# Which PSUM bank each matmul unit gets in a two-layer transformer kernel: fixed rings against earliest emptied

### Which function is being tuned?

```python
mod = silu(c) @ ada_w + ada_b
sh_msa, sc_msa, g_msa, sh_mlp, sc_mlp, g_mlp = split(mod, 6)
h = layer_norm(x) * (1 + sc_msa) + sh_msa
q, k, v = heads(h @ W_qkv + b_qkv)
att = softmax(q @ k.T / sqrt(18))              # per head, 512 x 512
x = x + g_msa * ((att @ v) @ W_proj + b_proj)
h = layer_norm(x) * (1 + sc_mlp) + sh_mlp
x = x + g_mlp * (gelu(h @ W_fc1 + b_fc1) @ W_fc2 + b_fc2)
```

### What was edited?

Only the assignment of banks is changed; steps, instructions and their order on each engine stay. A unit now gets, out of its set of banks, the one that is emptied earliest in the order of the steps. EMPTIED_BY names the step that empties a unit; for s1, s2, sel, ada_row, ada_t and ada_gate it is their own step. Inside the attention s1 and mx keep banks 0, 1, 2 and pv keeps 5, while s2 and all linear units share 3, 4, 6, 7; outside it every unit can have any of the eight.

```diff
-S1_BANKS, S2_BANKS, PV_BANK, LIN_BANKS = (0, 1, 2), (3, 4), 5, (6, 7)
-WIDE_BANKS = (6, 7, 0, 1, 2, 3, 4)
+S1_BANKS, PV_BANKS, REST_BANKS = (0, 1, 2), (5,), (3, 4, 6, 7)
 BANK = {}
+EMPTIED_BY = {"v": "v_out", "qk": "qk_out", "fc1": "fc1_out", "mx": "mx_lo", "ot": "o_norm", "pv": "o_out", "proj": "x1", "fc2": "x2",
+              "tr": "mod", "tro": "tro_lo"}
 
 
 def bank_units():
-    had = [0] * NBANK
-    turn = {}
-
-    def add(ring, *unit):
-        n = turn.get(ring, 0)
-        turn[ring] = n + 1
-        b = ring[n % len(ring)]
+    had, emptied = [0] * NBANK, list(range(-NBANK, 0))
+    at = {s: n for n, s in enumerate(STEPS)}
+    inside = False
+
+    def add(unit, n, by):
+        own = {"s1": S1_BANKS, "mx": S1_BANKS, "pv": PV_BANKS}.get(unit[0], REST_BANKS) if inside else range(NBANK)
+        b = min(own, key=lambda k: emptied[k])
+        assert emptied[b] < n <= at[by]
         BANK[unit] = (b, had[b])
         had[b] += 1
-
-    lin = WIDE_BANKS
-    for s in STEPS:
...
+        emptied[b] = at[by]
+
+    for n, s in enumerate(STEPS):
+        kind, args = s[0], s[1:]
+        inside = kind != "attention_end" and (inside or kind == "attention")
+        if kind == "pv":
+            layer, block, a = args
+            if block % 2 == 0 and a == 0:
+                add(("pv", layer, block // 2), n, ("o_out", layer, block // 2))
+        elif kind in ("tr", "tro"):
+            for part in ("_main", "_tail"):
+                add((kind + part,) + args, n, (EMPTIED_BY[kind],) + args)
+        elif kind == "fc2":
+            if args[2] == 0:
+                add(s[:3], n, ("x2",) + args[:2])
+        elif kind in EMPTIED_BY:
+            add(s, n, (EMPTIED_BY[kind],) + args)
+        elif kind in ("s1", "s2", "sel", "ada_row", "ada_t", "ada_gate"):
+            add(s, n, s)
...
-                    ps = ps_bank[PV_BANK]
+                    bank = BANK["pv", layer, g][0]
+                    ps = ps_bank[bank]
...
-                        last.then_inc(bank_done[PV_BANK] if kk else pv_half, 1)
+                        last.then_inc(bank_done[bank] if kk else pv_half, 1)
```

### What does the profiler show before the change?

The page is one execution under the profiler, slowest core; times in us unless marked ns, Lnnn a source line. Parts: engine busy times, 40 slices in busy tenths (PEclk is TensorE's granted clock), DMA queues, the critical chain, the costliest instruction groups (busy, mean ns, idle before and its releaser), DMA issues.

```text
span 299.0 us, 5579 instructions; the slowest of 8 cores (296.8 to 299.0 us)
## 1 busy us (share of the span) xinstructions
PE 258.0 (86%) x2003; PEld 200.5 (67%) x2003; DVE 179.2 (60%) x387; ACT 152.2 (51%) x295; POOL 99.5 (33%) x87
## 2 busy tenths in 40 slices
PE   0619879999999997988899887999999997979896
PEld 0219756856556574877799874786666665868895
DVE  6183658776566875227556566678777795047341
ACT  7143542586577557661133461268877567561220
POOL 5200007959746802002230003829970001003120
PEclk9999999999999999999999999799999999999999
DMA  6974003355425103000000000055000000000101
GB/s 127 274 162 129 3 0 89 84 142 140 139 63 107 41 12 87 3 0 0 2 0 2 0 0 3 1 140 161 23 2 1 3 1 4 2 0 2 39 0 42
DMA packets 11594, 15.20 MB, mean 51 GB/s; under 512 B 3168, under 2 KB 8772, under 8 KB 11568
## 3 DMA queue, kind: packets, MB, share of 16 engines
q1 hardware_dynamic: 11568, 14.85, 19.1%
HBM read 14.12 MB, written 0.59 MB: 49 GB/s over the span
## 4 chain that ended last, share of the span: by engine, by line
PE 59%; DVE 13%; issue 11%; ACT 9%; DMA 3%; POOL 2%; SPq 1%; ACTq 0%; DVEq 0%; POOLq 0%
PE ps L585 15%; PE ps L709 10%; PE ps L691 7%; PE ps L727 6%; PE ps L773 6%; DVE mx L1068 4%; PE ps L628 3%; PE ps L670 2%; ACT probs L896 2%; PE ps L586 2%; DMA probs<-L_cond_b_ada 2%; PE ps L671 2%; ACT hf L837 2%; PE ps L607 2%; POOL hid L1224 1%
## 5 line engine op out<-in xcount | busy, mean ns | idle before, releaser
L1068 DVE TENSOR_REDUCE mx<-ps 128x1 f32<-128x512 f32 x128 | 83.9, 684 | 32.6 <-PE ps L691 32.3
L896 ACT ACTIVATE probs<-ps 128x512 f32<-128x512 f32 x128 | 73.1, 591 | 38.0 <-PE ps L709 36.5
L709 PE MATMUL ps<-q_stack,k_stack 128*128 128x256 f32 x256 | 57.0, 308 | 4.8 <-ACT probs L896 2.8
L691 PE MATMUL ps<-k_stack,q_stack 128*128 128x512 f32 x128 | 52.6, 419 | 2.2 <-ACT k_stack L861 0.8
L709 PEld LDWEIGHTS ps<-q_stack,k_stack 128*128 128x128 f32 x256 | 39.8, 189 | 20.9 <-ACT probs L896 8.8
L727 PE MATMUL ps<-probs,v_sb 128*32 128x256 f32 x512 | 34.3, 385 | 1.6 <-ACT probs L896 1.6
L585 PE MATMUL ps<-hpost,w_fc 128*128 128x256 f32 x216 | 31.8, 288 | 1.6 <-DVE hpost L1036 1.6
L585 PEld LDWEIGHTS ps<-hpost,w_fc 128*128 128x128 f32 x216 | 28.3, 191 | 4.6 <-issue 2.5
L773 PE MATMUL ps<-w_fc,hid 128*128 128x288 f32 x216 | 30.4, 297 | 0.0
L691 PEld LDWEIGHTS ps<-k_stack,q_stack 128*128 128x128 f32 x128 | 24.2, 190 | 8.0 <-DVE mx L1068 3.9
L773 PEld LDWEIGHTS ps<-w_fc,hid 128*128 128x128 f32 x216 | 29.1, 188 | 0.0
(11 more groups left out here) (138 smaller groups left out, 398.6 us busy)
## 6 DMA issues: line engine op xcount, KB each, us to landing
w_stage<-L_cond_W_fc SPq DMA_DIRECT2D x4, 576.0 KB
w_stage<-L_cond_fc_w SPq DMA_DIRECT2D x4, 576.0 KB
uf<-L_cond_ada_w SPq DMA_DIRECT2D x3, 576.0 KB
probs<-L_cond_W_ada SPq DMA_DIRECT2D x2, 576.0 KB
q_stack<-hid SPq DMA_DIRECT2D x64, 2.0 KB
w_stage<-L_cond_W_qkv SPq DMA_DIRECT2D x2, 432.0 KB
residual<-x SPq DMA_DIRECT2D x2, 288.0 KB, 5.6
uf<-L_cond_W_ada SPq DMA_DIRECT2D x1, 576.0 KB
```

What stands on the lines that cost most here:

```text
L691: mm(ps[:, :], q_stack[:, i, p, q0:q0 + P], k_stack[:, p, :], start=True, stop=True).then_inc(done, 1)
L709: last = mm(ps[:, HALF * a:HALF * (a + 1)], k_stack[:, p, P * kt:P * (kt + 1)], q_stack[:, i, p, :], start=True, stop=True)
L896: fn(probs[:, n % 2, t % GROUP, :], ps[:, :], ACT.Exp, scale=SCALE).then_inc(free, 1)
L1068: v.tensor_reduce(mx[:, G % MX_RING, qt, 2 * pp + i:2 * pp + i + 1], ps[:, :], AX.X, ALU.max, negate=True).then_inc(free, 1)
```

### How long did it take before?

| | before |
|---|---|
| time, median of 3 executions | 301.67 us (300.7 to 322.11) |
| profiled execution: its own time / span of its slowest core | 300.79 us / 299.0 us |
| spans of the 8 cores | 296.8 to 299.0 us |
| TensorE busy with matmuls / loading weights | 258.0 us (86%) / 200.5 us (67%) |
| VectorE busy | 179.2 us (60%) |
| ScalarE busy | 152.2 us (51%) |
| GpSimd busy | 99.5 us (33%) |

### Faster or slower?

The edit saved 2.4% of the run time.

The changed kernel takes 293.68 us (median, 293.22 to 293.89) against 301.19 us: the ratio is 0.9759, with a 95% interval of 0.9726 to 0.9793, so it is faster by 2.4%. The 301.19 us is the median of four executions of which one, at 322.11 us, was in the slow state; the fast ones alone have a mean of 300.86 us against 293.62 us, 7.2 us apart, and the ratio is theirs. The mean span of the eight cores in the profiled executions fell from 297.9 to 290.8 us.

A forecast was written before the change was run, and what follows sets the result against it. TensorE's instruction walk was taken to bound the attention. Of 2.5 to 5 us of removable stops, 1 to 2 us come back, so some 2.5 us of 301.4 us go: 298.9 us, between 295.0 and 302.5 us.

The forecast's parts named there:

- The cause: In the attention, bursts of other ScalarE work leave both banks of the transposed scores full, so TensorE stands still.
- the removable stop: TensorE's stops at the transposed scores: 2.5 to 5 us removable, from 8.8 us idle weight loads, 2.8 us idle matmuls.
- what it let come back: At the maxima's banks, an earlier TensorE waits more for VectorE and the subtraction: about 1 to 2 us lost again.
- its sum of 2.5 us: Whole kernel: some 2.5 us of 301.4 us go, giving 298.9 us.
- faster by over 2%: Whole kernel: outcome faster by over 2%, given a chance of 0.09; within 2% was given 0.85.
- the wait for the subtraction of the maxima: In the attention, TensorE's 1.2 us wait for the small subtraction was expected to remain, and waits there to grow.
- Outside the attention nothing was to be had: Outside the attention, an eighth bank and the new order bring little, since stalls there are for data, not banks.
- The way to the other side: Transposed scores or linear units behind late-emptied banks: 20 waits of 0.43 us add 8.7 us, about 310 us; slower chance 0.06.

### Why was the prediction right on the cause and wrong on the size?

**The cause was the one named.** In the attention, TensorE stood still at the next transposed score whenever ScalarE had other work between two exponentials, since these scores had only two banks. With the change its weight loads wait 0.8 us in 2 pieces for the exponentials, before it was 8.8 us in 19. With everything of the change kept except that the transposed scores were put back on two banks, the kernel took 299.1 us against 293.7 us, with 10.7 us of such waits. That is 5.4 of the 7.2 us between the two kernels (300.9 and 293.6 us), and the main cause of the measured 2.4%. The two attention stretches shrank by 2.7 and 3.3 us, together 6.0 us, and with the two banks put back they took as long as before (145.5 against 145.3 us together).

**The step that failed is the size of the removable stop.** The prediction read 8.8 us of idle weight loads, took the 2.8 us of idle matmuls as what surely counts and the rest as partly hidden, and called 2.5 to 5 us removable. From the middle of that, less what it let come back, it made its sum of 2.5 us; the kernel won 7.2 us and took 293.7 us, outside the range of 295.0 to 302.5 us, and the prediction had given "faster by over 2%" a chance of 0.09. The 19 stops were worth 7.4 us, by the starts of the same matmuls before and after, although the kernel after still waits at a few of these places. Little of the idle weight loads was hidden: at the one stop followed unit by unit 0.26 us were lost up to the next unit and 0.11 us more within it, 0.37 us in all; the idle weight load said 0.41 us and the idle matmul 0.10 us. The matmuls' idle time is by far the lower of the two, since a matmul counts as busy to its end, in the time too in which the next one would have run over it. The same is seen in the whole: over the change the matmuls' idle time fell by 2.6 us (41.0 to 38.4) and their busy time by 4.6 us (258.0 to 253.4), with 2003 matmuls in both. An estimate from the one stop, 8.8 us less 19 times 0.04 us, is 8.0 us of lost time; less the 1 to 2 us that the prediction let come back, 6 to 7 us. It could have been made from the trace of the kernel before, where unhindered steps of 0.23 us stand beside the stop. The 301.4 us from which the prediction subtracts is no recorded time (the median on record then was 301.67 us); that moves its sum by a few tenths at most.

The Trainium skill, "Perfetto Trace Analysis", Tensor Engine Instruction, says that the end of a matmul in the profile is an estimate from its size and not observed. The stop above agrees with not reading lost time off such ends: they gave 0.10 us, starts against starts 0.37 us.

**What was to be given back had the right size and the wrong place.** The prediction let 1 to 2 us come back, at the maxima's banks. In the attentions 1.4 us came back, but nearly all of it elsewhere: two stops of 0.75 us moved on to the transposes of the attention's output, which wait 1.6 us in 2 pieces for ScalarE's copy. At the maxima the waits of the weight loads came out even: that of the scores grew from 3.9 to 4.5 us and that of the transposed maxima from 1.6 to 2.3 us, but the wait for the subtraction of the maxima, 1.2 us before, is gone. The prediction had counted it among what stays; it went because the banks of the maxima are now given by earliest emptied as well. With those three banks put back in turn that wait came back (3.0 us), the one for the maxima fell to 3.0 us, and the attention of layer 1 took 66.6 us instead of 65.6 us on every core; in the time of the kernel, 294.1 us, that isn't told apart from the change.

**Outside the attention nothing was to be had, as predicted; at its edge 0.8 us were.** With the new assignment only inside the attention the kernel took 293.0 us. The prediction didn't see that the first scores of layer 1, with which the second attention begins, stood behind units whose banks the copies into k_stack empty late; the weight loads waited 0.99 us there before, and the stretch between the attentions shrank from 62.65 to 61.83 us when these scores got other banks. That stretch is as short with the transposed scores put back on two banks. So 0.8 of the 1.5 us that such a kernel still won (ratio 0.9949, interval 0.9932 to 0.9966) lie there, and none in the attentions.

**The way to the other side was real, and the order of emptying closes it.** The prediction's case for a slower kernel was a transposed score put behind a bank that another engine empties late. With the four banks shared but given strictly in turn this happened: the matmuls of the transposed scores waited 3.3 us in 4 pieces for the projections' addition and 3.2 us in 2 for the transposed output, and the kernel took 299.2 us, although the waits for exponentials were gone there too. So sharing the banks removes one stop and, without the right order, brings in another of the same size. Choosing the bank emptied earliest in the list of steps puts such neighbours one to three positions further back; of VectorE's lag 0.7 us in 2 pieces is left there (the wait of the transposed scores for the residual). The other direction needs it too: with the linear units held to two of the four banks, in each layer a projection and a transpose came directly behind a transposed score just filled, their matmuls waited 1.8 and 1.2 us for its exponential, and the kernel took 297.3 us.

**What stays open.** The third bank for the transposed scores took 6.6 us of their wait away and 3.4 us off the attentions, the fourth 3.3 and 2.8 us. The traces show that other waits come up with the third bank (1.6 us for the copy of the attention's output, 2.1 us more for the maxima), which is about the difference; no run separates them. Nor does any run change the banks of layer 1's first scores alone: that they give the 0.8 us is read from the traces and the list of banks. Where the other 0.7 us lie that stayed won with two banks for the transposed scores isn't known.

### What carries over to other kernels?

Price a stop of TensorE by comparing the starts of the same two units with and without it, and follow them until the old pace is back: here 0.37 us were lost where the weight loads were idle for 0.41 us and the matmuls for only 0.10 us. Over 19 stops 7.4 us were lost for 8.8 us of idle weight loads and 2.8 us of idle matmuls, so here the first was much nearer the price. Then look for what will stop the engine next once these stops are gone: two of the longer ones here only moved. Where two kinds of work have two buffers each and the one stops at bursts of the engine that empties it, share the four, but give each unit the buffer that was emptied longest ago in the order of the program: shared in turn the same four banks won 0.4%, by earliest emptied 2.4%. Before sharing, list for each unit whom it follows in its buffer and how many positions back, and look at those right behind a slow or late emptier.

### What did the runs show of the hardware that was not expected?

Busy time of the matmuls isn't a constant of the work: in the two attention stretches the same 1159 matmuls, at a granted clock of 1.00 before and after, were busy for 139.1 us (73.16 + 65.94) with the stops and for 135.1 us (71.54 + 63.58) without most of them. The first matmul behind a stop of its weight load is listed as longer: 0.39 us against 0.28 us for the others of the transposed scores, and the second starts 0.22 us after it instead of 0.12 us.
